# A language-model layer in fp32 halves: VectorE makes the attention outputs' high half as well as their low half

## The diff under test

The high half of each pair's output (64 copies of 128 x 512 from PSUM) moves from ScalarE's stream to VectorE's, directly ahead of the subtraction that makes the low half. Both waits of the copy, on the value products and on the reuse of its slot in the ring, move with it. Nothing else is changed: the subtraction still waits on the semaphore `o_high`, now raised by its own engine.

```diff
-            def o_part(p):
-                act.wait_ge(valued, 2 * p + 2)
-                if p >= O_RING:
-                    act.wait_ge(w_full, NT * ((p - O_RING) // PAIRS + 1))
-                act.activation(o_hi[:, p % O_RING, :], o_bank, ACT.Copy).then_inc(o_high, 1)
-
...
                 for m in range(NT - 1):
                     if s < ALL:
                         exps(s, m)
-                if (s - LAG) % 2 == 0 and 2 + LAG <= s <= ALL + LAG:
-                    o_part((s - 2 - LAG) // 2)
                 if s < ALL:
                     exps(s, NT - 1)
...
-            def o_rest(p):
+            def o_halves(p):
+                dve.wait_ge(valued, 2 * p + 2)
+                if p >= O_RING:
+                    dve.wait_ge(w_full, NT * ((p - O_RING) // PAIRS + 1))
+                dve.tensor_copy(o_hi[:, p % O_RING, :], o_bank).then_inc(o_high, 1)
                 dve.wait_ge(o_high, p + 1)
                 dve.tensor_tensor(o_lo[:, p % O_RING, :], o_bank, o_hi[:, p % O_RING, :].bitcast(F32), ALU.subtract)\
                     .then_inc(o_low, 1)
...
                 if (s - LAG) % 2 == 0 and 2 + LAG <= s <= ALL + LAG:
-                    o_rest((s - 2 - LAG) // 2)
+                    o_halves((s - 2 - LAG) // 2)
```

## The computation

```python
# 8 sequences x 512 tokens, 16 heads of 64, 4 key/value heads
q = x_pos @ Wq ; k = x_pos @ Wk ; v = x_tok @ Wv      # q is rotated by a phase per head
att = q @ k.T / 8 + exp(alibi_log_slopes) * (i - j)    # causal mask
e = exp(att - max(att))
att = e / (1 + sum(e))
out = att @ v                                          # per head, 512 x 64
h = h + concat(out) @ Wo
h = h + ffn(layernorm(h))                              # U1, V1, gelu, U2, V2
```

## The kernel as it stood

| | |
|---|---|
| median of 3 | 1006.28 us (1006.02 to 1006.45) |
| the profiled execution's own time, its span | 1006.18 us, 1004.4 us |
| TensorE matmul busy | 875.8 us (87%) |
| ScalarE busy | 723.1 us (72%) |
| GpSimd busy | 630.9 us (63%) |
| VectorE busy | 611.1 us (61%) |
| shares of the chain that ended last | PE 51%, DVE 14%, ACT 12%, issue 8% |

### Profiler output for the unedited kernel

One profiled execution on the slowest core, in us unless ns is written; L12 is line 12 of the kernel. 1 busy time (PEld: TensorE's weight loads), 2 busy tenths in 40 slices (PEclk: granted clock), 3 DMA queues, 4 the chain that ended last, 5 costly groups with the idle time before them and its releaser, 6 DMA issues.

```text
span 1004.4 us, 16876 instructions
## 1 busy us (share of the span) xinstructions
PE 875.8 (87%) x5552; PEld 676.1 (67%) x5552; DVE 611.1 (61%) x1896; ACT 723.1 (72%) x1600; POOL 630.9 (63%) x600
## 2 busy tenths in 40 slices
PE   6999657999988998889888998899889988998876
PEld 5888545677865786568656875677567855786563
DVE  4565525777684658475847684767566765668321
ACT  6654236998678768886888687877787787868713
POOL 6000038999684878478857874887669775768520
PEclk9999867999999999999999999999999999999997
DMA  9232341001000200020001100010001000000000
GB/s 260 33 105 105 133 129 53 1 1 54 2 1 1 74 1 1 1 60 16 1 1 35 41 1 1 22 54 1 1 22 53 2 1 22 1 2 1 1 21 21
DMA packets 21206, 33.55 MB, mean 33 GB/s; under 512 B 2513, under 2 KB 18033, under 8 KB 21121
## 3 DMA queue, kind: packets, MB, share of 16 engines
q1 hardware_dynamic: 17360, 19.01, 5.8%
q0 software_dynamic: 3760, 13.48, 4.9%
HBM read 17.80 MB, written 14.68 MB: 32 GB/s over the span
## 4 chain that ended last, share of the span: by engine, by line
PE 51%; DVE 14%; ACT 12%; issue 8%; POOL 1%; DMA 0%; DVEq 0%; ACTq 0%; POOLq 0%
PE ps L972 15%; PE ps L1097 10%; PE ps L1081 8%; ACT probs L747 6%; PE ps L1069 5%; DVE probs L870 5%; PE ps L1070 4%; PE ps L1049 3%; ACT turned_sb L754 3%; PE ps L1043 2%; DVE q_both L887 1%; DVE xn L859 1%; PE ps L1044 1%; DVE sums L877 1%; ACT q_both L764 1%
## 5 line engine op out<-in xcount | busy, mean ns | idle before, releaser
L712 POOL TENSOR_SCALAR probs<-probs,sums 128x512 f32<-128x512 f32 (+3 forms) x512 | 546.4, 1085 | 200.7 <-DVE sums L879 200.3
L870 DVE CUSTOM_DVE_ANT_0 probs<-ps,causal,slope 128x512 f32<-128x512 f32 (+3 forms) x512 | 259.4, 547 | 81.0 <-PE ps L1070 79.1
L747 ACT ACTIVATE probs<-probs,least 128x512 f32<-128x512 f32 (+3 forms) x512 | 282.0, 553 | 23.3 <-DVE least L870 18.8
L754 ACT ACTIVATE turned_sb<-ps 128x1280 f32<-128x1280 f32 x128 | 157.4, 1230 | 89.4 <-PE ps L1081 89.4
L1069 PE MATMUL ps<-k_hi,q_both 128*128 128x512 f32 (+3 forms) x512 | 185.9, 363 | 33.4 <-DVE least L870 31.8
L1097 PE MATMUL ps<-turned_sb,token_rows 128*64 128x512 f32 (+3 forms) x1024 | 152.0, 438 | 29.6 <-ACT turned_sb L754 29.6
L1081 PE MATMUL ps<-ident,probs 128*128 128x128 f32 x1280 | 166.0, 278 | 4.0 <-POOL probs L712 4.0
L1070 PE MATMUL ps<-k_lo,q_both 128*128 128x512 f32 (+3 forms) x512 | 154.5, 327 | 0.0
L1097 PEld LDWEIGHTS ps<-turned_sb,token_rows 128*64 128x64 f32 x1024 | 74.7, 136 | 116.8 <-issue 100.4
L1081 PEld LDWEIGHTS ps<-ident,probs 128*128 128x128 f32 x1280 | 147.8, 144 | 7.0 <-POOL probs L712 5.4
L1069 PEld LDWEIGHTS ps<-k_hi,q_both 128*128 128x128 f32 x512 | 98.2, 192 | 78.8 <-DVE least L870 54.8
(11 more groups left out here) (191 smaller groups left out, 1446.6 us busy)
## 6 DMA issues: line engine op xcount, KB each, us to landing
out_dram<-token_rows SPq DMA_DIRECT2D x7, 512.0 KB, 2.9
early_rows<-made SPq DMA_DIRECT2D x4, 768.0 KB, 3.6
token_table<-made SPq DMA_DIRECT2D x4, 768.0 KB, 5.3
rows<-in_L_tok_codebook_dram SPq DMA_DIRECT2D x4, 512.0 KB, 8.0
early_values<-xn SPq DMA_DIRECT2D x4, 512.0 KB, 3.0
token_table<-xn SPq DMA_DIRECT2D x4, 512.0 KB, 4.4
w_f<-in_L_tok_W_dram SPq DMA_DIRECT2D x2, 512.0 KB, 6.3
w_f<-in_L_tok_W_dram SPq DMA_DIRECT2D x4, 256.0 KB, 8.1
```

What stands on the lines that cost most here:

```text
L712: ins = pool.tensor_scalar(at, at, recip[:, s % P_RING, q:q + 1], None, ALU.mult)
L747: act.activation(at, at, ACT.Exp, bias=least[:, s % P_RING, q:q + 1], scale=-1.0, accum_out=sums[:, s % P_RING, q:q + 1]).then_inc(exped, 1)
L754: act.activation(turned_sb[:, s % 2, :], turn_ps, ACT.Copy).then_inc(moved, 1)
L870: dve.tensor_tensor_reduce(out=probs[:, s % P_RING, at], in0=bank(unit % 2)[:, UNIT_AT[q]:UNIT_AT[q] + P * (q + 1)], in1=causal[:, at], sc ...
```

## A guess before measuring

TensorE was longest (875.8 us busy of 1004.4), with the chain of waits through VectorE and ScalarE where it lacks other work. 1006.3 + 8.4 + 3 - 1.5 = 1016 us; predicted 1015.5 us, between 1007 and 1026.

## On the chip

Slower: a run takes 1.5% more time than it did.

The changed kernel takes 1018.59 us (median of 4, 1018.08 to 1020.21) against 1006.15 us for the kernel before on the same chips. The ratio is 1.0147, 95% interval 1.0116 to 1.0179: 12.4 us slower. The profiled execution itself took 1020.21 us, with a span of 1018.4 us.

What follows compares the result with a forecast made beforehand.

Steps and rivals of the forecast that it cites:

- Direction and mechanism: Even slots: VectorE's added copy delays TensorE's next score tiles, removing ScalarE's copy gives nothing there; chance of slower 0.86.
- The term of 14 slots at 0.6 us, 8.4 us: Where the chain, read in stretches of 50 us, has o_lo on it 14 times, each loses 0.6 us.
- The allowance of 3 us for slots that newly join the chain: In other slots output products (2.87 us) or a key product (0.75 us) hide most of 0.6 us; 3 us allowed.
- Given back ahead of the gelu burst, 1 to 1.5 us: In seven slots ahead of the gelu burst o_hi itself is on the chain; 0.15 to 0.2 us saved each.
- The price of VectorE's copy, 0.6 us: Each of 64 added VectorE copies estimated at 0.6 us, from the subtraction's 692 ns and ScalarE's copy's 598 ns.
- The other side: ScalarE's later moves and exponentials come 0.5 us earlier in most pairs, 0.2 us for 40 pairs: 1002 us; faster 0.08.

## Review

### Why the direction and the range held, and which terms of the sum did not

**The main cause.** The moved copy lengthens VectorE's stream between one head's last score tile and the next head's first, and TensorE waits there for a score bank. In the slots with nothing else to give TensorE, the wait grew from 0.43 to 0.94 us. With only the copies of slots 8, 14, 0 and 2 moved, the kernel took 1011.84 us; with only those of slots 4, 6, 10 and 12, 999.59 us; with none, 999.95 us, all three with the same filler products. So the loss of 12 us lies in half of the copies. It is made of two parts. The direct one is 0.98 us a sequence, 6.9 us in seven. The other is TensorE's granted clock, which dropped to 1.2 GHz more often. From the second sequence to the last of the 128 slots the traced execution of the changed kernel has three more such falls than that of the kernel before (seven against four), of 1.6 us each, 4.8 us. With 0.3 us by which the layer's first slot starts later, these make the 12.1 us by which the last slot starts later. A fourth fall behind the last slot goes with most of the 1.9 us that are left of the 14.0 between the two spans.

**What in the clock's part is shown.** In slot 14 of a sequence TensorE's wait grew from 0.43 to 0.93 us (to 0.82 to 0.88 where ScalarE kept its copy), with one of 0.85 us close behind it. Behind this longer pair the clock fell in 8 of 28 places, over the four traces with VectorE's added work there; behind the shorter pair in none of 21, over the three traces without. So a lengthened wait can bring falls. The three extra falls in slot 11 stand behind a wait that the change left as it was (1.94 to 1.97 us in all 14 places); why they became more is not shown.

**Direction and mechanism: right.** The prediction said that slots count and not totals, that TensorE waits for VectorE in the even slots without output products or a key product behind them, and that ScalarE's copy had lain in time that ScalarE waited anyway. The traces show each: ScalarE's 30 us of saved work came back as 35.5 us more of waiting for VectorE.

**The term of 14 slots at 0.6 us, 8.4 us: mis-sized twice.** It counted the places where the subtraction was on the chain and charged each the full copy. But from VectorE's last tile of one head to its first of the next, slot 14 grew from 1.55 to 2.05 us, by 0.50, although the copy put 0.72 us ahead of the subtraction. The rest came out of three small gaps of 0.06 to 0.08 us that closed, ahead of the subtraction, the inversion of the sums and the tile. The first two had stood where ScalarE's copy and its last exponential ended (637.18 us, with the subtraction at 637.21, and 637.87, with the inversion at 637.90), so VectorE seems to have waited for them; why the third closed is not known. Slot 14 grew by 0.49, slot 8 by 0.45 of which slot 9 gave 0.10 back, and slots 0 to 2 by 0.33 together. On the other side, three places a sequence kept a loss (a fourth, slot 0, got it back in slot 1), and not the two of 14 in seven sequences.

**The allowance of 3 us for slots that newly join the chain: too crude, in the end.** The prediction added 3 us for slots in which TensorE has other products to fill the gap. With the 8.4 us this makes 11.4 us, against 8.1 us measured directly (0.98 + 0.17 us a sequence, times seven). Where the output products or the gelu burst fill the gap, nothing was lost: with only those copies moved the kernel took 999.59 us against 999.95. The slot by slot answer was in the trace of before: how long TensorE stands behind the score tile that follows the subtraction.

**Slots with the copy on VectorE's critical stretch that cost nothing.** Slot 10 has the copy on the chain after (at 607.86 us in one sequence) and its length is unchanged. VectorE had waited 0.55 us there for ScalarE's copy of the normalised `h` (`y_hi`), and the moved copy filled that wait. The prediction had not seen such a case; the chain alone would have charged it 0.6 us.

**Given back ahead of the gelu burst, 1 to 1.5 us: right where it can be read.** Slot 12 got shorter by 0.15 to 0.19 us in the four sequences whose clock level there was the same in both traces; at that rate it is 1.1 to 1.2 us in seven.

**The price of VectorE's copy, 0.6 us: near.** It lasts 687 ns, as the subtraction does, and holds the subtraction back by 0.72 us, 0.61 of it on the chain. VectorE's busy time rose by 31 us and not by the 38 forecast, ScalarE's fell by 30, near the 32 forecast; neither enters the sum.

**The clock: not in the prediction at all.** About 5 of the 12 us came from it in the traced pair. So the forecast of 1015.5 us came as near to 1018.6 as it did by two errors of opposite sign, and that is luck: 3 us too much for the direct cost (9.9 with what is given back taken off, against 6.9), and nothing for the clock. That a fall costs 1.6 us is read from slots 11 and 12, which take 22.5 us together with it and 20.9 without, in the same trace. That it is the clock which costs this, the kernel before shows with twelve useless products in the wait of slot 11: all four falls were gone, and it ran in 999.95 us against 1004.78 without them. In the changed kernel the same products took 1018.6 down to 1012.3 and not to 1007.4; two new falls behind slot 14 are 3.2 us of that difference.

**The other side, ScalarE's earlier work makes the kernel faster (1002 us): refuted.** With the copy left on ScalarE and added on VectorE as well, the kernel took 1014.42 us against 1012.34 with it on VectorE alone. The relief is worth about 2 us (the intervals allow up to some 5), not the 12 or more that the other side needed.

### What to carry to other kernels

Moving an operation between two engines that are both below the longest one is priced slot by slot. Find the instruction that the longest engine waits for behind it and how long that wait is; an operation in front of it costs its own time less whatever wait it fills, and one in front of work that is covered costs nothing: here 32 copies were free in sum and 32 cost 12 us. A relieved engine gains little while the work that it waits for comes from the engine that got the load (here about 2 us of 30). And where TensorE idles a microsecond or two between bursts, look at the granted clock behind each such wait: filling it with useless products was worth 4.8 us here. Then look again, as falls can come up at the next idle place.

### What the runs showed of the hardware that was not expected

- TensorE's granted clock fell to 1.2 GHz behind waits as short as 1.95 us, and behind two waits of 0.94 and 0.85 us close together (in 8 of 28 places, and in none of 21 where the first was 0.43 us), in a stretch that was otherwise busy at 2.4 GHz. Each such fall cost 1.6 us: products of 512 columns took 0.63 us instead of 0.40, of 256 columns 0.42 instead of 0.28. It came in some sequences and not in others with the same waits.
- VectorE's plain copy of 128 x 512 from PSUM to fp32r took 687 ns, the two-operand subtraction 692 ns, ScalarE's copy 598 ns.
